# Earlier load of the third tree's weights, and the weighing of values moved into the softmax rounds

### Which function is being tuned?

```python
def _fff(x, node_w, node_b, w1, b1, w2, b2):
    cur = jnp.zeros((N,), jnp.int32)
    for _ in range(DEPTH):                      # DEPTH = 4
        score = jnp.einsum('nd,nd->n', xf, node_w[cur]) + node_b[cur]
        cur = 2 * cur + 1 + (score >= 0).astype(jnp.int32)
    leaf = cur - N_NODES
    sel = jax.nn.one_hot(leaf, N_LEAVES, dtype=xf.dtype)
    hidden_all = jax.nn.relu(jnp.einsum('nd,ldh->lnh', xf, w1) + b1[:, None, :])
    hidden = hidden_all * sel.T[:, :, None]
    return jnp.einsum('lnh,lho->no', hidden, w2) + sel @ b2
...
q = _fff(x, q_...); k = _fff(x, k_...); v = _fff(x, v_...)
attn = jax.nn.softmax(jnp.einsum('bqd,bkd->bqk', q, k) * scale, axis=-1)
return jnp.einsum('bqk,bkd->bqd', attn, v)
...
h = tokens(x)
h = h + attention_16_heads(layernorm(h))
h = h + ffn(layernorm(h))                       # ffn is the part above
```

### Which lines change?

The third tree's weights get a place that nothing uses in this stage: w1 lies over the softmax buffers, w2 behind them. They are issued with those of trees 0 and 1, ahead of the first token load. In the last stage the work is put in another order on all engines. Products run one group ahead and keys two groups ahead, and the products with v of group g-1, with their sums, sit in round g. These products now cycle through three PSUM banks (5 to 7), where they had eight.

```diff
+AT_W2 = AT_PROBST + TILES * ROWS
...
-        w1_sb = [over(f"w1_{t}", at, [128, W1_TREE]) for t, at in enumerate((AT_Q, AT_K, AT_XN))]
-        w2_sb = [over(f"w2_{t}", at + W1_TREE, [128, W2_TREE]) for t, at in enumerate((AT_Q, AT_K, AT_XN))]
+        w1_sb = [over(f"w1_{t}", at, [128, W1_TREE]) for t, at in enumerate((AT_Q, AT_K, AT_SOFT))]
+        w2_sb = [over(f"w2_{t}", at, [128, W2_TREE]) for t, at in enumerate((AT_Q + W1_TREE, AT_K + W1_TREE, AT_W2))]
...
+        def result_bank(g, half):
+            return banks[5 + (2 * g + half) % 3]
...
             sp.wait_ge(wo_done, PAIRS * GROUPS)
-            load_weights(1)
+            for tree in range(1, TREES):
+                load_weights(tree)
             for i in range(XS_BUFS):
                 load_tokens(i)
             for i in range(NBLOCKS):
-                if i == BLOCKS + 4 * CHUNK:
-                    sp.wait_ge(scattered[2], 16 * TILES)
-                    load_weights(2)
                 if i + XS_BUFS < NBLOCKS:
                     load_tokens(i + XS_BUFS)
                 store_block(i)
...
@@ ScalarE
             second_half(k_got, 0, GROUPS + 1)
+            second_half(k_got, 1, GROUPS + 2)
+            exps(0)
             for g in range(GROUPS):
+                if g + 2 < GROUPS:
+                    second_half(k_got, g + 2, GROUPS + g + 3)
+                probs_out(g)
                 if g + 1 < GROUPS:
-                    second_half(k_got, g + 1, GROUPS + g + 2)
-                exps(g)
-                probs_out(g)
+                    exps(g + 1)
...
@@ VectorE
-            first_half(k_got, 0, GROUPS + 1)
-            for g in range(GROUPS):
-                softmax_in(g)
-                if g:
-                    invert_sums(g - 1)
-                if g + 1 < GROUPS:
-                    first_half(k_got, g + 1, GROUPS + g + 2)
-            invert_sums(GROUPS - 1)
-
-            dve.wait_ge(inv_ready, GROUPS)
-            for g in range(GROUPS):
+            def weighted(g):
+                dve.wait_ge(inv_ready, g + 1)
                 for t in range(width(g)):
...
-                                                          banks[g % 4 * 2 + t // 2][0:R, t % 2 * D:(t % 2 + 1) * D],
+                                                          result_bank(g, t // 2)[0:R, t % 2 * D:(t % 2 + 1) * D],
...
+            first_half(k_got, 0, GROUPS + 1)
+            softmax_in(0)
+            first_half(k_got, 1, GROUPS + 2)
+            for g in range(GROUPS):
+                if g + 1 < GROUPS:
+                    softmax_in(g + 1)
+                if g + 2 < GROUPS:
+                    first_half(k_got, g + 2, GROUPS + g + 3)
+                invert_sums(g)
+                if g:
+                    weighted(g - 1)
+            weighted(GROUPS - 1)
...
@@ TensorE
             def weigh(g):
+                pe.wait_ge(pt_ready, g + 1)
                 pe.wait_ge(v_in[g], 16 * width(g))
                 for t in range(width(g)):
-                    if g >= 4 and t % 2 == 0:
-                        pe.wait_ge(out_ready, 2 * (g - 4) + t // 2 + 1)
+                    if t % 2 == 0 and 2 * g + t // 2 >= 3:
+                        pe.wait_ge(out_ready, 2 * g + t // 2 - 2)
...
             turn_keys(0)
+            attend(0)
+            turn_keys(1)
             for g in range(GROUPS):
-                attend(g)
+                if g + 1 < GROUPS:
+                    attend(g + 1)
+                if g + 2 < GROUPS:
+                    turn_keys(g + 2)
+                turn_probs(g)
                 if g:
-                    turn_probs(g - 1)
-                if g + 1 < GROUPS:
-                    turn_keys(g + 1)
-            turn_probs(GROUPS - 1)
-            pe.wait_ge(pt_ready, GROUPS)
-            for g in range(GROUPS):
-                weigh(g)
+                    weigh(g - 1)
+            weigh(GROUPS - 1)
```

More of the change, by code:

```diff
@@ L82 @@
 AT_PROBST = AT_PROBS + W
+AT_W2 = AT_PROBST + TILES * ROWS
 BEHIND = 2 * 2 * GT * 2 * ROWS + 2 * W + 3 * 2 * W + 2 * KD * W
-assert AT_PROBST + TILES * ROWS <= ARENA + BEHIND
+assert AT_W2 + W2_TREE <= ARENA + BEHIND and W1_TREE <= AT_W2 - AT_SOFT
 assert PLACE >= TILES * D and AT_Q >= WT and AT_K <= WK and AT_XS <= WO
@@ L1389, in weigh @@
             def weigh(g):
+                pe.wait_ge(pt_ready, g + 1)
                 pe.wait_ge(v_in[g], 16 * width(g))
                 for t in range(width(g)):
-                    if g >= 4 and t % 2 == 0:
-                        pe.wait_ge(out_ready, 2 * (g - 4) + t // 2 + 1)
+                    if t % 2 == 0 and 2 * g + t // 2 >= 3:
+                        pe.wait_ge(out_ready, 2 * g + t // 2 - 2)
                     at = g * GT + t
-                    last = nc.tensor.matmul(banks[g % 4 * 2 + t // 2][0:R, t % 2 * D:(t % 2 + 1) * D],
+                    last = nc.tensor.matmul(result_bank(g, t // 2)[0:R, t % 2 * D:(t % 2 + 1) * D],
                                             probsT[:, at * R:(at + 1) * R], v_got[0:R, at, :], start=True, stop=True,
```

### What does the profiler show before the change?

One profiled execution on the slowest core, in us unless ns is written; L12 is line 12 of the kernel. 1 busy time (PEld: TensorE's weight loads), 2 busy tenths in 40 slices (PEclk: granted clock), 3 DMA queues, 4 the chain that ended last, 5 costly groups with the idle time before them and its releaser, 6 DMA issues.

```text
span 662.3 us, 12451 instructions
## 1 busy us (share of the span) xinstructions
PE 574.1 (87%) x4535; PEld 525.0 (79%) x4535; DVE 369.9 (56%) x876; ACT 245.5 (37%) x524; POOL 204.1 (31%) x171
## 2 busy tenths in 40 slices
PE   4699999999999999999999998840199995899767
PEld 4699999998999989998999987720199884789655
DVE  5576475748474675748475756564045442355345
ACT  5262224313341334313332333300066554466560
POOL 2041011103030032103010290207777774173470
PEclk9699999999999999999999999975599998799898
DMA  9799200200020000100000000352499999897335
GB/s 331 246 386 384 112 1 1 84 1 1 1 85 1 1 1 1 43 1 1 1 1 2 1 1 1 115 145 91 130 304 305 307 324 274 255 294 238 95 94 166
DMA packets 59382, 79.96 MB, mean 121 GB/s; under 512 B 6937, under 2 KB 50313, under 8 KB 58745
## 3 DMA queue, kind: packets, MB, share of 16 engines
q1 hardware_dynamic: 52988, 64.03, 29.1%
q0 software_dynamic: 6336, 15.15, 8.1%
HBM read 41.54 MB, written 37.62 MB: 120 GB/s over the span
## 4 chain that ended last, share of the span: by engine, by line
PE 74%; DVE 8%; DMA 6%; POOL 4%; issue 3%; ACT 3%; SPq 1%; DVEq 0%; ACTq 0%; POOLq 0%
PE bank L1124 15%; PE bank L1113 10%; PE bank L1165 9%; PE bank L1082 7%; PE bank L1137 7%; PE bank L1153 6%; PE bank L1346 5%; PE bank L1331 5%; POOL xs L530 3%; DMA over_xs<-xs 3%; PE bank L1321 3%; DMA ys<-over_y 2%; PE bank L1194 1%; PE bank L1376 1%; DVE over_out L1063 1%
## 5 line engine op out<-in xcount | busy, mean ns | idle before, releaser
L1124 PE MATMUL bank<-sb_xT,sb_arena 128*128 128x448 f32 (+1 forms) x576 | 120.7, 356 | 3.2 <-DVE sb_v_sb L774 1.9
L585 ACT ACTIVATE sb_q_pad<-bank,sb_cols_sb 64x448 fp32r<-64x448 f32 (+1 forms) x96 | 57.5, 599 | 160.1 <-PE bank L1124 159.5
L1124 PEld LDWEIGHTS bank<-sb_xT,sb_arena 128*128 128x128 f32 x576 | 99.4, 190 | 12.4 <-issue 3.8
L784 DVE SCALAR_TENSOR_TENSOR sb_q_pad<-bank,sb_cols_sb,sb_q_pad 64x448 fp32r<-64x448 f32 (+1 forms) x96 | 61.9, 644 | 66.4 <-ACT sb_q_pad L585 65.2
L1000 DVE COPY over_xsT<-bank 128x256 f32<-128x256 f32 x105 | 44.5, 424 | 80.9 <-PE bank L1321 76.9
L1321 PE MATMUL bank<-sb_id_sb,over_xs 128*128 128x128 f32 x210 | 42.2, 283 | 45.8 <-DMA over_xs<-xs 45.8
L1321 PEld LDWEIGHTS bank<-sb_id_sb,over_xs 128*128 128x128 f32 x210 | 30.2, 147 | 57.1 <-DMA over_xs<-xs 46.7
L530 POOL DMA_INDIRECT xs<-over_xn_all,sb_x_raw x66 | 62.5, 948 | 40.2 <-DVE sb_x_raw L982 20.4
L1165 PE MATMUL bank<-sb_arena,sb_pairT 128*112 128x256 f32 x528 | 73.6, 287 | 0.0
L1113 PE MATMUL bank<-sb_arena,sb_xT 128*112 128x256 f32 x528 | 68.6, 287 | 1.6 <-DVE sb_xT L767 1.4
L1165 PEld LDWEIGHTS bank<-sb_arena,sb_pairT 128*112 128x112 f32 x528 | 64.5, 175 | 6.1 <-issue 0.4
(11 more groups left out here) (112 smaller groups left out, 886.2 us busy)
## 6 DMA issues: line engine op xcount, KB each, us to landing
xs<-sb_xT SPq DMA_DIRECT2D x3, 4480.0 KB, 26.4
over_xs<-xs SPq DMA_DIRECT2D x105, 128.0 KB
ys<-over_y SPq DMA_DIRECT2D x105, 128.0 KB
sb_x_raw<-x SPq DMA_DIRECT2D x11, 672.0 KB, 6.2
sb_h_all<-weights SPq DMA_DIRECT2D x9, 512.0 KB, 5.4
over_w<-w SPq DMA_DIRECT2D x3, 1056.0 KB
over_w<-w SPq DMA_DIRECT2D x3, 1040.0 KB
out<-over_out SPq DMA_DIRECT2D x5, 448.0 KB, 3.4
```

Source lines behind the costliest of these rows:

```text
L585: last = nc.scalar.activation(q_pad[rows, 0, j % 2, 0:nt, half, :], qk_banks(nt, j)[0][rows, 0:nt * R].rearrange("p (t r) -> p t r", r=R), ...
L784: last = nc.vector.scalar_tensor_tensor(q_pad[rows, 1, j % 2, 0:nt, half, :], qk_banks(nt, j)[0][rows, 0:nt * R].rearrange("p (t r) -> p t ...
L1124: last = nc.tensor.matmul(bank[:, 0:nt * R], in_w(at, k, 128 * j, 128, a), xT[:, b, k, 0:nt * R], start=(n == 0), stop=(n == 5))
```

### How fast was the old version?

| what | value |
|---|---|
| time, median of 3 | 663.54 us |
| the profiled execution: its own time, its span | 664.3 us, 662.3 us |
| busy: TensorE (PE), VectorE (DVE), ScalarE (ACT), GpSimd (POOL) | 574.1, 369.9, 245.5, 204.1 us |
| first scatter of tree 0 (POOL) | 446.35 us |
| 430 to 440 us: DMA share | 0.73 |
| 440 to 450 us: PE busy, DMA share | 1.03 us, 0.25 |
| 450 to 470 us: PE busy, DMA share | 0 us, 0.30 |
| 490 to 500 us: PE busy, DMA share | 10.00 us, 1.00 |
| last leaf product ends, first turn of keys begins | 617.06, 617.58 us |
| one group's q times k products at full clock | 1.82 us |
| a v gather, a store of the output: issue to landing | 2.7, 3.4 us (medians) |
| weights of one tree | 1056 KB and 1040 KB |

### What happened to the run time?

The edit saved 2.8% of the run time.

The kernel after takes 644.71 us (median of 4 runs, 644.21 to 647.21) against 663.73 us before (4 runs). The ratio is 0.9724, with a 95% interval of 0.9695 to 0.9752. That is 19.0 us less. The profiled execution's span is 642.5 us, against 662.3 us.

What follows compares the result with a forecast made beforehand. The prediction took the blocks as bound by TensorE, fed by full DMAs. From 663.5 us it took 10.5 us for the weights' move and 7 us for the tail, giving 646 us, range 641 to 653.

Steps and rivals of the forecast that it cites:

- Both mechanisms: Third tree's weights moved out of the blocks, 10.5 us less; weighing moved inside the tail's rounds, 7 us less.
- the weights' place in time: Blocks: moving the third tree's 2.1 MB from ahead of token loads to the 440 to 470 us gap saves 10.5 us.
- The term that was too small: Windows from 550 to 570 us: stall and slow restart cost about 12 us, of which 10.5 us was credited.
- More than the 12 buffers cover: Blocks from 67 on: a token load behind the weights lands 17.23 us after issue, beyond what 12 buffers cover.
- The gap is free: 440 to 470 us, DMA share 0.25 to 0.30: weights load there and the first block should start when it did.
- The tail: After the blocks: with weighing inside the rounds, the end comes at 655 instead of 662.3 us, 7 us less.
- The term that was off: End of the tail, behind the last group's products and sums: 3.4 us for the store.
- The rounds fit beside the gathers: Tail: TensorE's rounds grow from 4.0 to about 5.3 us, still fitting beside the gathers, 5.0 us a group.
- The way to a slower kernel: Scatters held up about 7 us, stall given back later, tail gain eaten by longer rounds: 670 us; slower, chance 0.02.

### Why was the prediction right?

I forecast 646 us (641 to 653), and 644.71 us was measured. Both mechanisms were right: the early load took a stall out of the blocks, and the overlap shortened the tail. Both sizes were off, in opposite directions, so it is partly luck that the sum came within 1.3 us.

- **Main cause, the weights' place in time: forecast 10.5 us, measured 13.8 us.** I said that 2.1 MB issued at block 55, among token loads on full DMAs, made TensorE stop, and that the gap ahead of the blocks takes them free of charge. In the trace the blocks end at 603.27 us instead of 617.06 us. With the third tree's weights back at block 55, in their new place and without any wait for the scatters, the stall returned (9.7 us of waiting in one piece, where it was 10.0 us) and the kernel took 656.79 us. With the early weights alone and the old tail it took 651.33 us. By the medians this half brings 11.8 to 12.1 us of the 19.0 us. The 13.8 us are of two single executions, and about 0.9 us of them lies in short waits for result stores at 510 to 540 us, which differ from one execution to the next.
- **The term that was too small.** I took the stall as about 12 us and then credited only 10.5 us, in case the full DMAs gave some back. The windows of before already held more: 10 - 5.55 is 4.45 us (TensorE was busy without a break until it stopped), 10 - 4.48 x 0.50 is 7.76 us, and the window after it, at clock 0.91, loses 10 x 0.09 = 0.9 us, together about 13.1 us. Nothing was given back: in the kernel after, those windows are 10.00 busy at clock 1.00.
- **"More than the 12 buffers cover" was the wrong size for a right sign.** I said that the token load behind the weights landed 17.23 us after its issue, later than 12 buffers can bridge. At 1.09 us a block they would bridge 13 us, but only 7 blocks were loaded or on their way beyond those turned (67 loads, 60 blocks), 7.6 us of work. With half of the bytes at block 55 the load landed 13.09 us after its issue, which 12 blocks in hand would have all but covered; the kernel took 652.32 us, 7.6 us more than the changed kernel, and TensorE waited 3.8 us.
- **The gap is free.** TensorE has nothing to do there and GpSimd's scatters go out one by one. With the weights beside them the first block started at 477.7 us, against 477.6 us before.
- **The tail: forecast 7 us, measured 6.0 us.** I said that once the weighing sits in the rounds, the chain of v gathers sets the end and only the last group is left behind it. The trace agrees: the first gather is issued 3.01 us after the blocks end, 22 of them take 26.9 us, the last group's products begin 2.33 us later and take 1.10 us, its sums end at 637.59 us. The term that was off is the end: I put 3.4 us for the store, and from the last sum to the end of the span it takes 4.9 us. The kernel before already showed 4.3 us there (658.01 us to 662.3 us).
- **The overlap, more than the new order of the rounds, made that gain.** With the new order and all the weighing behind the rounds, the tail took 43.1 us and the kernel 650.03 us. With the old order (and the early weights) it was 44.2 us, with the overlap 39.2 us: 1.1 us for the new order, 3.9 us for the overlap. The 1.0 us left of the 6.0 us goes with a group of products that ran partly at the lower clock in the kernel before (3.06 us, not 1.82 us) and not in the one with the early weights alone.
- **The rounds fit beside the gathers, but only just.** I forecast rounds of 5.3 us. On the chain the rounds with weighing start at 621.68 and 626.14 us, 4.5 us apart, which is less than four gathers (5.0 us). Two groups of q times k products and the turns of keys behind them ran partly at the lower clock (1.2 GHz level; 2.98 and 2.67 us instead of 1.82 us, 1.25 and 1.49 us instead of 0.78 us). These 3.2 us used most of the slack, and TensorE waited only 0.35 us before the last group. In four other kernels with this tail it waited 0.8 to 1.4 us there, and the tail was 38.6 to 39.0 us. The profile names no releaser for that wait. At that point only the gathers were still to come, so I take it for them.
- **The way to a slower kernel** (scatters delayed by 7 us, stall returned later, tail gain eaten) did not happen in any of its three parts.

### What carries over to other kernels?

Where the DMAs are already full, a large load costs at least about its transfer time (2.1 MB at 300 GB/s is about 7 us, an estimate from the windows) in each way tried here: 12 us at block 55, 7.8 us at block 20, and 15.7 us from another engine's queue. In a gap where the compute engine waits for something else it cost nothing that the trace shows. Look for that gap first, then for SBUF that is dead at that time (here the softmax buffers). Count the prefetch lead from the trace (loads issued less blocks used), not from the number of buffers, and where a serial chain of gathers ends a kernel, put the work on each part right behind it and leave only the last part over.

### What did the runs show of the hardware that I had not expected?

- A stall cost more than its idle time. A wait of 10.0 us in the kernel before was followed by a stretch at clock 0.50, and leaf products took 0.85 us instead of 0.44 us. The loss was 13.1 us. With half of the bytes, 3.8 us of waiting made 6.6 us of loss in the two windows, with a mean granted clock of 0.66 in the second. The Trainium skill, in "TensorE: Matmul & The Clock Gate" under "What's actually happening", calls the lower clock the default, which activity lifts. The rows agree: leaf products ran at 0.85 us behind each of these two waits and at 0.44 us again once TensorE had been busy for some blocks.
- Moving the late load to a second engine's queue did not help but hurt. The delay passed from the token loads (17.03 us) to the result stores (17.24 us), and the kernel took 660.40 us instead of 656.79 us.
